# Moving the first Gelu and its split behind the last attention block's softmax, in a fused RWKV, cross-attention and MLP kernel

## The edit

It does four things in the last attention and leaves all arithmetic as it was. On VectorE, `h1_low(0)` and `h1_low(1)` come before `group_max(b, 1)` instead of behind it, and the first `split_hidden` comes behind `inverse_sums`. On ScalarE, the first `hidden` (Gelu) moves from ahead of the last `exps` to behind `keep_inverse`, and `mlp_input(b - 1)` takes its old place. The bias tile `b1v` moves into memory that the last sequence's `cx_hi` held, so its load is issued behind the second half of `w2`, once all key and value products are done.

```diff
-        b1v = room_t.take("b1v", [P, NF])
...
         hid_hi = [room.take(f"hid_hi{i}", [P, 4 * P], F32R) for i in range(2)]
+        b1v = room.take("b1v", [P, NF])
...
             sp.dma_start(w2[:, 0:NF // 2, :], a["w2"][:, 0:NF // 2]).then_inc(s["w2_loaded"], 16)
-            sp.dma_start(b1v[:, :], a["b1"]).then_inc(s["b1_loaded"], 16)
             load_latents(B - 1)
             wait(sp, "w2_loaded", 16)
             wait(sp, "kv_ready", B * NPC)
             sp.dma_start(w2[:, NF // 2:NF, :], a["w2"][:, NF // 2:NF]).then_inc(s["w2_loaded"], 16)
+            sp.dma_start(b1v[:, :], a["b1"]).then_inc(s["b1_loaded"], 16)
...
                 attention_low(b - 1)
-                group_max(b, 1)
                 h1_low(0)
                 h1_low(1)
+                group_max(b, 1)
                 w1_low(0, 0, 0)
...
                 group_max(b, 3)
-                split_hidden(0, 0, 0)
                 inverse_sums(b)
...
             last_attention(B - 1)
+            split_hidden(0, 0, 0)
             attention_output(B - 1)
...
                 keep_turned(b, 2)
-                act.wait_ge(s["b1_loaded"], 16)
-                hidden(0, 0, 0, first=True)
+                mlp_input(b - 1)
                 exps(b, 3)
                 keep_turned(b, 3)
                 keep_inverse(b)
+                act.wait_ge(s["b1_loaded"], 16)
+                hidden(0, 0, 0, first=True)
                 w1_high(0, 2)
                 attention_high(b)
                 act.wait_ge(s["w1_loaded"], 32)
                 act.wait_ge(s["w2_loaded"], 32)
                 hidden(0, 1, 1, first=True)
-                mlp_input(b - 1)
                 w2_high(1, 1)
```

## What the kernel has to compute

```python
residual = latents
h = jnp.concatenate([x, latents], axis=1)                # 375 + 112 keys
q = (latents @ q_w + q_b).reshape(b, k_len, NH, DH)      # 16 heads of 32
kv = (h @ kv_w + kv_b).reshape(b, p + k_len, NH, DH, 2)
kmat, v = (kv[..., 0], kv[..., 1])
attn = jnp.einsum('bkhd,bnhd->bhkn', q, kmat) / DH
attn = jax.nn.softmax(jnp.where(mask, attn, -jnp.inf), axis=-1)
attn_out = jnp.einsum('bhkn,bnhd->bkhd', attn, v).reshape(b, k_len, H)
attn_out = attn_out @ out_w + out_b + residual
out = rmsnorm(attn_out, postnorm_w)
out = jax.nn.gelu(out @ mlp_w1 + mlp_b1) @ mlp_w2 + mlp_b2   # 512 -> 2048 -> 512
return out + residual
```

## Baseline

| what | value |
|---|---|
| median of 3 runs | 913.19 us (913.12 to 915.03) |
| profiled execution | 913.19 us, span 911.4 us, mean granted TensorE clock 0.985 |
| busy in the span | TensorE 859.8 us (94%), VectorE 563.8 (62%), ScalarE 429.3 (47%) |
| TensorE busy, 740 to 750 us | 9.50 of 10.00 us, clock 1.00 |
| TensorE busy, 750 to 757 us | 6.76 of 7.00 us, clock 1.00 |
| TensorE busy, 757 to 765 us | 8.00 of 8.00 us, clock 1.00 |
| first Gelu (L1428, 128x512) | starts 745.56 us, 0.69 us; a table load of 1.28 us before it and one after it |
| last group of heads: masking starts, exponentials start | VectorE at 746.36 us, ScalarE at 747.56 us |
| second half of `w2`, 2048 KB | issued at 744.26 us, the stretch's two such transfers 7.9 us to landing |

### Profiler output for the unedited kernel

One profiled execution on the slowest core, in us unless ns is written; L12 is line 12 of the kernel. 1 busy time (PEld: TensorE's weight loads), 2 busy tenths in 40 slices (PEclk: granted clock), 3 DMA queues, 4 the chain that ended last, 5 costly groups with the idle time before them and its releaser, 6 DMA issues.

```text
span 911.4 us, 17166 instructions
## 1 busy us (share of the span) xinstructions
PE 859.8 (94%) x6636; PEld 670.1 (74%) x6636; DVE 563.8 (62%) x1310; ACT 429.3 (47%) x965; POOL 228.7 (25%) x242
## 2 busy tenths in 40 slices
PE   6677999999999998999999999999989999999998
PEld 5656777776867765676787777877767777888987
DVE  3498999999999988552233453333334365544654
ACT  3313242424242435344666685757656785333442
POOL 3455555464646457200000000000000000110100
PEclk9988999999999998999999999999999999999999
DMA  7657655554547352104002020102140231000200
GB/s 270 156 104 224 164 144 155 145 149 141 153 117 172 96 152 74 50 21 116 8 8 85 8 63 2 62 2 62 29 184 1 104 120 77 0 0 0 82 0 35
DMA packets 44424, 80.56 MB, mean 88 GB/s; under 512 B 21485, under 2 KB 27629, under 8 KB 42558
## 3 DMA queue, kind: packets, MB, share of 16 engines
q1 hardware_dynamic: 44350, 79.55, 30.9%
HBM read 70.36 MB, written 9.18 MB: 87 GB/s over the span
## 4 chain that ended last, share of the span: by engine, by line
PE 46%; ACT 3%; DMA 1%; issue 1%; DVE 1%; SPq 0%; DVEq 0%
PE bank L1851 9%; PE bank L1838 8%; PE bank L1709 8%; PE bank L1715 7%; PE bank L1801 4%; PE bank L1793 3%; PE bank L1823 3%; PE bank L1757 2%; PE bank L1743 2%; ACT smb L1289 2%; DMA cx<-latc_scratch 1%; ACT pts L1297 1%; PE bank L1811 1%; PE bank L1464 0%; ACT cx_hi L1180 0%
## 5 line engine op out<-in xcount | busy, mean ns | idle before, releaser
L900 DVE CUSTOM_DVE_ANT_0 smb<-bank,mask 112x487 f32<-112x487 f32 x128 | 78.1, 660 | 125.8 <-issue 125.8
L693 DVE TENSOR_TENSOR_SCAN scan<-bank,scan 128x448 f32<-128x448 f32 x128 | 132.0, 1073 | 8.4 <-POOL scan L547 8.4
L1470 PEld LDWEIGHTS bank<-xj,front 128*128 128x128 f32 x1024 | 119.5, 196 | 13.6 <-issue 8.1
L544 POOL TENSOR_TENSOR scan<-scan,ks 128x896 f32<-128x896 f32 x64 | 124.2, 1940 | 10.1 <-DMA scan<-v_scratch 9.8
L1470 PE MATMUL bank<-xj,front 128*128 128x112 f32 x1024 | 121.9, 280 | 4.9 <-POOL xj L535 4.9
L1289 ACT ACTIVATE smb<-smb,nmax 112x487 f32<-112x487 f32 x128 | 88.3, 691 | 65.4 <-DVE nmax L900 64.9
L521 POOL TENSOR_TENSOR small<-small,neghalf 112x1 f32<-112x1 f32 x24 | 13.4, 560 | 367.9 <-DVE small L932 274.0
L700 DVE TENSOR_TENSOR scan<-scan,bank 128x896 f32<-128x896 f32 x64 | 68.8, 1077 | 0.8
L535 POOL TENSOR_TENSOR xj<-tmp,xa 128x448 f32<-128x448 f32 x40 | 42.5, 1064 | 81.0 <-DVE tmp L662 81.0
L1801 PE MATMUL bank<-ident,smb 112*122 112x112 f32 x512 | 56.9, 262 | 4.1 <-ACT smb L1289 3.7
L1801 PEld LDWEIGHTS bank<-ident,smb 112*122 112x122 f32 x512 | 52.3, 139 | 10.0 <-ACT smb L1289 5.8
(11 more groups left out here) (195 smaller groups left out, 1759.1 us busy)
## 6 DMA issues: line engine op xcount, KB each, us to landing
scan<-v_scratch SPq DMA_DIRECT2D x64, 448.0 KB, 5.7
cx<-in_ctxt SPq DMA_DIRECT2D x8, 750.0 KB, 5.4
raw_w<-in_wbig SPq DMA_DIRECT2D x4, 1024.0 KB, 8.0
w<-in_w SPq DMA_DIRECT2D x2, 2048.0 KB, 7.9
v_scratch<-vt SPq DMA_DIRECT2D x64, 56.0 KB, 1.8
w<-in_w SPq DMA_DIRECT2D x1, 3328.0 KB, 11.1
tail<-in_wbig SPq DMA_DIRECT2D x3, 1024.0 KB, 10.5
front<-in_wbig SPq DMA_DIRECT2D x2, 1024.0 KB, 10.0
```

What stands on the lines that cost most here:

```text
L544: g.tensor_tensor(buf[:, :, :], buf[:, :, :], ks[b % 2][:, k:k + 1, 0:T].broadcast_to([P, VS, T]), ALU.mult).then_inc(s["a_ready"], 1)
L693: n = v.tensor_tensor_scan(flat, decay, flat, 0.0, ALU.mult, ALU.add)
L900: v.tensor_tensor_reduce(sm[r], bank[r][0:T, 0:NKEY], mask_b[b % 2][:, :], -1.0 / DH, 3e38, ALU.add, ALU.min, nmax[:, h:h + 1]).then_inc(s ...
L1470: i = t_.matmul(tiles(dst)[:, m, :], w[:, k, m * P:(m + 1) * P], x[:, k, :], start=k == 0, stop=k == NT - 1)
```

## On the chip

Change in run time: +0.61%.

The changed kernel takes 918.87 us (median of 6 runs, 918.43 to 920.54) against 912.85 us for the kernel before (6 runs). The medians lie 6.0 us apart. The ratio of the runs, by which this text goes, is 1.0061, with a 95% interval of 1.0043 to 1.0080: about 5.6 us slower, 3.9 to 7.3. In all, the record lists 39 runs of the changed kernel, from 914.53 to 923.09 us, with a median of 918.81.

A forecast was written before the change was run, and what follows sets the result against it. TensorE was taken to bound the stretch, so only waits in its own list cost time. Terms 1.4 - 0.5 + 2.65 + 0.4 gave about 4 us, hence 917.1 us, range 915.4 to 918.8.

The forecast's parts named there:

- Direction and bound: TensorE, busy nearly all of 740 to 765 us, bounds this stretch; only waits in its list cost; about 4 us slower.
- The masks of group two: Group two: low parts first start group_max 1.8 us later; TensorE's other work hides 0.4, about 1.4 us stay.
- The gain at the last exponentials: Last exponentials, after two table loads and a Gelu leave: start at about 747.1 instead of 747.56, 0.5 us gained.
- The wait at the first output products: First output products: TensorE waits 2.65 us for the hidden split's end at 755.3; late bias may add 0.4 us.
- the bias: First output products: queued behind w2, it lands near 753 and may add 0.4 us.

The follow-up runs named there:

- the second set: The changed kernel with no edit, run again beside the kernel before: 916.47 us, ratio 1.0052 (1.0032 to 1.0073).

## Afterwards

### Why the prediction had the direction and the waits right, and the size too small

**The main cause.** The change makes the kernel about 5.6 us slower (918.87 against 912.85 us, ratio 1.0061), and most of that comes from moving the first Gelu behind the last attention's inverse sums. TensorE finishes the weighted values at 756.66 us and then stands still for 2.94 us, until the table load, the Gelu and its split are done; behind that wait its granted clock is 0.50 for seven products, so that the first twelve output products take 4.52 us instead of 3.07, counted from their start. With the Gelu and its split moved alone, the bias loaded early and the masks of group two in their old place, the kernel loses 3.91 us by its profile: the wait and the slow products, less half a microsecond gained at the last exponentials. The rest is the new order on VectorE, which costs 1.60 us.

**Direction and bound: right.** The prediction said that TensorE bounds this stretch, that only waits in its own list count, and that nothing later gives time back. From the end of the first output products to the end of the span the two kernels take the same 155.3 us.

**The masks of group two: right, a little small.** It said that putting the low parts ahead of the masks delays these by 1.8 us, that other work of TensorE hides 0.4 us of it, and that 1.4 us stay on the path. The masks came 1.74 us later, and only 0.14 us of that was hidden. Between the weighted values of groups one and two, the changed kernel takes 10.73 us instead of 9.13, which is 1.60 us more. With that order alone it was 1.63 us. The sixteen transposes of group two now wait 0.48 us and then follow the exponentials one by one, in 2.65 us instead of 1.70.

**The gain at the last exponentials: right.** Two table loads and a Gelu leave ScalarE's list there, 3.25 us of work, and 1.11 us of `mlp_input` come in for them; but it said that only 0.5 us is gained, because the exponentials wait for the masks. Measured 0.49 us (15.25 us from group two's to group four's weighted values before, 14.76 after), and ScalarE stands idle for 1.83 us ahead of them until the masks are there.

**The wait at the first output products: right in sum by luck, wrong in its parts.** It put 2.65 us on the table load, Gelu and split, and 0.4 us on the bias, loaded late. The start of the first output products moved by 3.01 us beyond all earlier shifts, where 3.05 was said. But the bias adds nothing: issued at 748.70 us with 7.2 us to landing, it was there at about 755.9, just ahead of the end of ScalarE's copy at 756.31, and with it loaded early the wait is 2.94 us as well. In its place the copy of the inverse sums waited for TensorE's product and ended 0.2 us later than reckoned, and the first product started 0.1 us behind the end of the split. These happen to make up for most of the 0.4. By the Trainium skill, "ScalarE: Activation LUTs", section "What ACT_TABLE_LOAD costs", a switch takes a load of about 1.28 us and a drain of about 1.38 us besides. The load agrees with this trace (1.28 us); the drain does not show: the Gelu starts 1.31 us after the end of the copy ahead of the load.

**The term that was missing: the clock.** The sum let every product behind the wait run at its old pace. In fact TensorE's granted clock, 1.00 up to the wait, was 0.50 (1.2 GHz) from 759.60 to 762.0 us, after 2.94 us without work, and seven products followed each other every 0.43 us instead of 0.23. That is 1.45 us, and 1.60 - 0.49 + 3.01 + 1.45 gives the 5.57 us between the profiles; the prediction's terms gave 4. The trace of the kernel before had such a case to read, as TensorE began the sixteen transposes of an earlier group of heads:
```profile
676.48 3.10 PE L1801 MATMUL bank<-ident,smb 112*122 112x112 f32 x16 [3.65 <-ACT smb L1289]
```
Behind these 3.65 us without work its granted clock is 0.50 from 678 to 681 us, and the products there follow each other every 0.43 us. Filling the wait with 11 products of no use kept the clock at 1.00, let the twelve output products take 3.04 us again, and brought all that follows 1.47 us forward. The Trainium skill says in "TensorE: Matmul & The Clock Gate", section "What's actually happening", that "the default state is throttled, and activity releases the throttle"; these traces agree: the clock is 0.50 behind the idle stretch and back at 1.00 from 764 us on, with TensorE busy throughout.

**The number.** 917.1 us was said, with a range up to 918.8; the median of the six runs is 918.87, 0.07 us above that range. Most of the 1.8 us between forecast and median is the 1.45 us of slow clock, though single runs scatter by more than that. "Slower by over 0.2%", given 89%, came true.

**What stays open.** The split's own place on VectorE was not tried apart from the Gelu's; the trace shows VectorE idle for 4.12 us until the Gelu ended, which leaves it no share. Nor was `mlp_input`'s move tried alone. That the slow clock costs 1.5 us of the kernel's whole time is shown by profiles and not by the medians of the runs. That the whole loss is 5.6 us, and not 4.7, rests on the profiles and on the first set of runs; the second set gave 2.9 to 6.7.

### What to carry to other kernels

Work taken off an engine that is not the bottleneck is worth only what the wait behind it gives: 3.25 us left ScalarE's list ahead of the exponentials, 1.11 us took their place, and 0.49 us was gained; the same Gelu further back was the one thing that the bottleneck needed next, and cost 3.0 us. Before moving an operation later, find its first reader on the bottleneck engine and add up the chain from the new place to that reader. If that leaves the bottleneck TensorE idle for microseconds, look in the trace for a gap of that kind and read the granted clock behind it, and carry the slow products as a term of its own: here 1.45 us beside a gap of 2.94 us.

### What the runs showed of the hardware that was not expected

A single idle stretch of 2.94 to 2.96 us took TensorE from clock 1.00 to 0.50 in all three profiles that had it (two of the changed kernel, one of the late Gelu alone), although it had been busy for nearly all of the 12 us before (12.12 of 12.60 us). It then ran seven products of 512 columns at the lower level each time or nearly so (the twelve took 4.52, 4.45 and 4.53 us), and in the one kernel where products whose results nobody reads filled that stretch, the clock did not fall.

The length of an idle stretch alone does not settle it. At about 350 to 358 us TensorE stands idle for 1.54 us, works for 0.97 us and stands idle for 1.66 or 1.67 us more, in all six profiles. Behind that the clock was 0.50 in three of them (the kernel before, the late Gelu alone, the filled one) and 1.00 in the other three.

The time ahead of the change scatters much more than the time behind it: the mark, up to which all six profiled kernels do the same work in the same order, lay between 724.44 and 730.20 us, and the same kernel had both of these values. In the first of its two profiles TensorE's mean clock over the first 100 us was 0.85, against 0.91 in the profile of the kernel before. Distances from a mark just ahead of the change repeated to 0.1 us and showed effects of 0.5 us, where the intervals of the ratios are 3 to 4 us wide.
